# Parts of a layer's opening steps handed from one engine to another, a load split, and the order of work rewritten, in a fused Mamba and expert kernel on 8 cores

## The chip, the cores and the metric

One Trainium2 chip, eight cores. Every core runs the same program on its own data and none waits for another. The metric is the device time of one execution in microseconds (us), on the slowest core. Engines are named as in the profile: PE is TensorE (PEld its weight loads), DVE VectorE, ACT ScalarE, POOL GpSimd, SP SyncE, which here only issues transfers.

## The reference, cut to what matters

```python
xn = layernorm(x)                                   # x: 4 sequences, 256 tokens, 256 channels
xz = rmsnorm(xn, ln1_w) @ in_proj_w.T               # z 2048, xBC 2176, dt 32
xBC = silu(causal_conv(xBC, 4 taps) + conv_b)       # x 2048, B 64, C 64
dt = softplus(dt + dt_bias)
h = exp(A * dt) * h + dt * x * B                    # scan over the tokens
y = rmsnorm((h @ C + D * x) * silu(z)) @ out_proj_w.T
x1 = xn + y
s = x1 + (silu(gate) * up) @ mlp_out_w.T            # gate, up = rmsnorm(x1) @ mlp_in_w.T
g = silu(shared_experts(xn) + top2_of_8_experts(xn))
out = x + s * g
```

## The kernel before

A core owns 128 tokens of one sequence (part OWN) and also takes the 128 tokens ahead of them (part PRE), from which it computes the state that is carried into its own part. Channels are cut into tiles of 128. The x part of the projection is worked in eight units of two tiles (0 to 7) and a unit "bc" of one tile; z in four quads; the experts' gate and up weights in five blocks (`expert_block`).

**Opening.** DVE takes mean and variance of each part (lines 427 to 433), POOL raises the variances to the power of minus one half (line 957, two instructions), DVE subtracts the mean and multiplies by that factor in one instruction per part (line 436), PE transposes both parts (line 1205), and ACT and DVE each copy one half of the transposed tokens out, times ln1 (lines 764 and 441). Then PE projects dt (1018, 1022) and units 0, bc and 1 directly from the loaded weights (1046), and DVE and ACT work dt through a softplus (459 to 492). `cumulate` (1054 to 1056) sums the logarithms of the decays.

**Split units.** Units 2 to 7 are multiplied as a high and a low part, each rounded to the type fp32r: ACT writes `wx_hi` (774), POOL writes `wx_lo` as the difference (929), and PE takes three products (1038 to 1040). The tokens are split likewise: ACT `xrT_hi` (770), POOL `xrT_lo` (924). The weights of x come in five transfers, `WX_CHUNKS`, in one array in memory: (0), (1, bc), (2, 3), (4, 5), (6, 7). SP issues them as chunks 0, 1, 2, 4, 3, all on one queue, with the large weights behind.

**Convolution.** For each unit ACT multiplies the first tap and adds the bias (694), and for units 2 to 7 the last tap into another buffer (697); DVE adds the other taps from the PSUM bank (365); POOL adds the last tap of units 2 to 7 (920, `add_last_tap`); ACT takes the silu (709). Then PE transposes quads of x (1090, `transpose_x`), DVE weighs them (388), DVE scans the decays, which come back from a small array in memory by transfer (381), POOL weighs them (935), and PE multiplies (1106 `carried`, 1116 `heads_out`).

**What sets the order.** Each engine runs a list written out by hand, in order; engines wait for one another through semaphores. The eight PSUM banks are given out by `FILL_ORDER`: a filling of a bank waits until the bank's filling before it has been read. An instruction that waits holds up all that stand behind it on its engine. `load_decays` and `load_carried` wait on SP until both small writes of the decays, which ACT issues (797, 799), have landed.

Of the kernel before, what the change touches and what calls it, by code (L numbers as in the profile page):

```python
# [12 lines left out]
P = 128  # L13
# [38 lines left out]
WX_CHUNKS = ((0,), (1, "bc"), (2, 3), (4, 5), (6, 7))  # L52
# [11 lines left out]
    [(("xr", 0), 0), (("xr", 1), 1), ("dt", 2), (("x", 0), 3), (("x", "bc"), 4), (("x", 1), 5), ("cum", 6), (("x", 2), 7),  # L64
     (("x", 7), 0), (("x", 3), 1), (("x", 4), 2), (("x", 5), 6), (("z", 1), 3), (("x", 6), 5), (("z", 0), 7), (("xt",
     0, PRE), 1), (("xt", 0, OWN), 4), (("g", 0), 2), (("up", 0), 1), ("sb", 4), (("g", 2), 2), (("up", 2), 6),
     ("eye", 1), (("z", 3), 7), (("xt", 1, PRE), 5), (("xt", 1, OWN), 4), (("cy", 0), 3), (("g", 1), 5), (("up", 1),
     4), (("z", 2), 5), (("xt", 2, PRE), 0), (("xt", 2, OWN), 2), (("y", 0), 4), (("cy", 1), 3), (("xt", 3, PRE), 7),
     (("xt", 3, OWN), 6), (("ht", 0), 5), (("cy", 2), 0), (("y", 1), 2), (("cy", 3), 3), (("ht", 1), 7), (("g", 4),
     6), (("up", 4), 5), (("g", 3), 4), (("up", 3), 2), (("y", 2), 6), (("y", 3), 0), (("ht", 2), 4), ("op", 7),  # L70
     (("ht", 3), 2), ("down", 5), ("ssq", 3), (("x1t", 0), 6), (("x1t", 1), 0), (("mg", 0), 2), (("mu", 0), 4),
     (("mg", 1), 3), (("mht", 0), 7), (("mu", 1), 6), (("mht", 1), 0), (("mdown", 0), 5), (("mdown", 1), 2), (("mht",
     2), 3), (("mht", 3), 7)])
# [4 lines left out]
def build(nc, x, wx, wgu, wz, wd, wo, mi, mo, pack_a_in, pack_b_in, pack_c_in, decay_rows, out):  # L78
    with ExitStack() as ctx:
# [130 lines left out]
        names = ("xr_high", "xr_split", "warm_ready", "power_ready", "ones_ready", "stats_step", "var_ready", "rstd_ready", "normed",  # L210
# [34 lines left out]
        def made(ins, name):  # L245
            ins.then_inc(S[name], 1)
# [22 lines left out]
        def _(sp):  # L269
# [55 lines left out]
            load_wx(2)  # L325
            load_wx(4)
            load_wx(3)
            load_gu(2)
            load_wz(0)
            load_gu(0)  # L330
            load_wz(1)
            load_decays(0)
            load_gu(1)
            load_carried()
            load_decays(1)
            load_gu(4)
            load_gu(3)
            load_wo(0)
            load_wo(1)
            load_wd(0)  # L340
            load_wd(1)
            load_mi(0)
# [9 lines left out]
        def _(dve):  # L352
# [69 lines left out]
            def normalise():  # L422
# [180 lines left out]
            factors()  # L603
            place_xr()
            bias_dt()
            negate_dt()
            add_one()
# [3 lines left out]
            finish_dt()  # L611
            log_decay()
            tap(0, 1)
            sigmoid_sum()
            tap(0, 2)
            tap(0, 3)
            tap(1, 1)
            sigmoid()
            best()
            tap(1, 2)  # L620
            tap("bc", 1)
            tap(1, 3)
            tap("bc", 2)
            best_index()
            tap(2, 1)
            tap(2, 2)
            tap(3, 1)
            tap(3, 2)
            best_weight()
            tap("bc", 3)  # L630
            prefix_weight()
            best_masks()
            tap(4, 1)
            tap(4, 2)
            weigh_x(0)
            both_masks()
            tap(5, 1)
            normalise_xn()
            expert_weights()
            tap(5, 2)  # L640
            expert_hidden(0)
            tap(6, 1)
            tap(6, 2)
            scan(0)
            scan(1)
            weigh_x(1)
            tap(7, 1)
            scan(2)
            tap(7, 2)
            expert_hidden(1)  # L650
            scale_carried(0)
            scan(3)
            expert_hidden(2)
            weigh_x(2)
            scale_carried(1)
            weigh_x(3)
            gated(0)
            scan(4)
            gated(1)
            scan(5)  # L660
            scan(6)
            scan(7)
            scale_carried(2)
            expert_hidden(3)
            expert_hidden(4)
            scale_carried(3)
            gated(2)
# [17 lines left out]
        def _(act):  # L685
# [64 lines left out]
            def begin():  # L750
                act.dma_start(x_sb[:, OWN, :], x[OWN]).then_inc(loaded_x[OWN], 16)
                act.dma_start(pack_b[:], pack_b_in).then_inc(loaded_b, 16)
                act.preload_act_table_set("natural_log_exp_and_others")
                act.wait_ge(loaded_b, 16)
                made(act.activation(exp_a, exp_a, ACT.Exp), "exp_a_ready")
                act.wait_ge(loaded_a, 16)
                for k in range(KH):
                    ins = act.activation(wdg_sb[:, k, 0:HEADS], wdg_sb[:, k, 0:HEADS], ACT.Copy, scale=small["ln1"][:, k:k + 1])
                made(ins, "wdg_ready")
# [586 lines left out]
```

## Time and profile before

| | us |
|---|---|
| time, median of 3 runs | 85.05 (84.77 to 85.33) |
| the profiled execution | 84.66 |
| its span, slowest core (6) | 82.8 |
| spans of the eight cores | 82.0 to 82.8 |
| PE busy | 78.1 (94%) |
| DVE, ACT, POOL busy | 57.5, 54.3, 43.7 |

The span runs from the first to the last instruction on the core; 1.86 us of the profiled execution's time lie around it. TensorE's granted clock is full in every slice and on every core. The page's chain of work that ended last is 63% PE. Where a row gives a count, its duration reaches from the first start to the last end of the group.

### The profile page before, as it was taken

How to read it: one execution, taken by the hardware profiler on the slowest of the kernel's cores; microseconds unless marked ns; L12 is line 12 of the kernel's file. 1: busy time of each engine (PE TensorE's matmuls, PEld its weight loads, DVE VectorE, ACT ScalarE, POOL GpSimd, SP SyncE). 2: the span in 40 equal slices, each digit the busy share in tenths (PEclk: the TensorE clock that was granted, in tenths of full speed). 3: DMA queues.
4: the chain of work that ended last, by engine and by line, in shares of the span. 5: the costliest groups of instructions: out<-in, count | busy, mean ns of one | idle time of the engine just before them, and what ended most of it. 6: DMA issues, size and time to landing. Idle time of an engine off the chain costs nothing.

```text
span 82.8 us, 1592 instructions; the slowest of 8 cores (82.0 to 82.8 us)
## 1 busy us (share of the span) xinstructions
PE 78.1 (94%) x504; PEld 64.3 (78%) x504; DVE 57.5 (70%) x134; ACT 54.3 (66%) x125; POOL 43.7 (53%) x41
## 2 busy tenths in 40 slices
PE   5999997999999999999999999999999999999960
PEld 2336885999999666996989886598888888878950
DVE  0355735999799999979998999391544369943040
ACT  1436339959999899985897207999995077715300
POOL 1050508965853605980799789998970200970000
PEclk9999999999999999999999999999999999999999
DMA  0969999999937999999999999999999100000002
GB/s 8 262 159 273 282 317 343 318 349 313 350 143 230 210 282 245 253 210 337 402 335 352 337 344 359 301 337 349 352 333 400 44 0 0 4 8 0 0 0 63
DMA packets 4551, 19.04 MB, mean 230 GB/s; under 512 B 512, under 2 KB 1472, under 8 KB 3520
## 3 DMA queue, kind: packets, MB, share of 16 engines
q1 hardware_dynamic: 4160, 18.64, 71.6%
q10 hardware_dynamic: 384, 0.31, 1.2%
q8 instruction: 4, 0.07, 0.3%
q14 instruction: 3, 0.02, 0.1%
HBM read 18.79 MB, written 0.16 MB: 229 GB/s over the span
## 4 chain that ended last, share of the span: by engine, by line
PE 63%; DMA 10%; ACT 9%; DVE 7%; issue 3%; SPq 3%; ACTq 1%; DVEq 0%
PE bank L1078 15%; DMA wx_sb<-in_wx 10%; PE bank L1135 8%; PE bank L1154 7%; PE bank L1106 5%; PE bank L1116 5%; ACT acc L694 5%; PE bank L1171 5%; PE bank L1067 4%; PE bank L1190 4%; DVE acc L365 4%; PE bank L1090 3%; PE bank L1174 2%; ACT wx_hi L774 2%; PE bank L1126 2%
## 5 line engine op out<-in xcount | busy, mean ns | idle before, releaser
L365 DVE SCALAR_TENSOR_TENSOR acc<-bank,pack_b,acc 128x255 f32<-128x255 f32 (+2 forms) x36 | 15.0, 469 | 2.7 <-ACT acc L694 2.1
L1078 PE MATMUL bank<-wgu_sb,xr 128*128 128x352 f32 x40 | 12.7, 464 | 0.1
L920 POOL TENSOR_TENSOR acc<-acc,last_tap 128x506 f32<-128x506 f32 x6 | 7.6, 1266 | 9.2 <-DVE acc L365 9.2
L1078 PEld LDWEIGHTS bank<-wgu_sb,xr 128*128 128x128 f32 x40 | 7.3, 190 | 3.8 <-DVE acc L365 0.3
L935 POOL TENSOR_TENSOR m<-m,s_own 128x512 f32<-128x512 f32 x8 | 10.0, 1276 | 0.3 <-DVE m L381 0.3
L929 POOL TENSOR_TENSOR wx_lo<-wx_sb,wx_hi 128x512 fp32r<-128x512 f32 x6 | 7.6, 1290 | 4.8 <-ACT wx_hi L774 4.8
L381 DVE TENSOR_TENSOR_SCAN m<-m,bank 128x512 f32<-128x512 f32 x8 | 9.4, 1200 | 0.0
L694 ACT ACTIVATE acc<-bank,pack_b 128x256 f32<-128x256 f32 x16 | 9.0, 572 | 0.0
L1067 PEld LDWEIGHTS bank<-xrT,wz_sb 128*128 128x128 f32 x64 | 7.6, 192 | 0.4
L1067 PE MATMUL bank<-xrT,wz_sb 128*128 128x128 f32 x64 | 7.8, 275 | 0.0
L1135 PE MATMUL bank<-wo_sb,cp 128*128 128x256 f32 x32 | 7.6, 382 | 0.0
L1038 PE MATMUL bank<-xrT_hi,wx_hi 128*128 128x256 f32 x24 | 7.1, 295 | 0.6 <-POOL wx_lo L929 0.6
L1040 PE MATMUL bank<-xrT_hi,wx_lo 128*128 128x256 f32 x24 | 6.8, 282 | 0.0
L1039 PE MATMUL bank<-xrT_lo,wx_hi 128*128 128x256 f32 x24 | 6.7, 281 | 0.0
L733 ACT ACTIVATE wo_sb<-wo_sb,pack_c 128x256 f32<-128x256 f32 x16 | 6.7, 500 | 0.0
L716 ACT ACTIVATE wx_sb<-bank,factor 128x352 f32<-128x352 f32 x5 | 2.8, 552 | 5.9 <-PE bank L1078 5.8
L1196 PE MATMUL bank<-warm 128*128 128x512 bf16 x15 | 5.7, 547 | 1.0 <-POOL warm L951 1.0
L1154 PE MATMUL bank<-wd_sb,xsT 128*128 128x256 f32 (+1 forms) x28 | 6.5, 379 | 0.0
L1135 PEld LDWEIGHTS bank<-wo_sb,cp 128*128 128x128 f32 x32 | 5.8, 190 | 0.7
L697 ACT ACTIVATE last_tap<-bank,pack_b 128x253 f32<-128x253 f32 x12 | 5.9, 491 | 0.0
L1154 PEld LDWEIGHTS bank<-wd_sb,xsT 128*128 128x128 f32 (+1 forms) x28 | 5.2, 190 | 0.7
L1038 PEld LDWEIGHTS bank<-xrT_hi,wx_hi 128*128 128x128 f32 x24 | 4.5, 188 | 1.0 <-issue 0.8
(140 smaller groups left out, 172.8 us busy)
## 6 DMA issues: line engine op xcount, KB each, us to landing
wgu_sb<-in_wgu SPq DMA_DIRECT2D x5, 704.0 KB, 16.4
wz_sb<-in_wz SPq DMA_DIRECT2D x2, 1024.0 KB, 16.6
m<-decay_rows SPq DMA_DIRECT2D x2, 1024.0 KB, 11.1
wo_sb<-in_wo SPq DMA_DIRECT2D x2, 1024.0 KB, 21.0
mi_sb<-in_mi SPq DMA_DIRECT2D x2, 1024.0 KB, 29.4
wd_sb<-in_wd SPq DMA_DIRECT2D x2, 896.0 KB, 25.3
wx_sb<-in_wx SPq DMA_DIRECT2D x3, 512.0 KB, 9.7
cp<-decay_rows SPq DMA_DIRECT2D x2, 512.0 KB, 12.6
```

What stands on the lines that cost most here:

```text
L365: ins = dve.scalar_tensor_tensor(a, pb[:, jj * SEQ:jj * SEQ + SEQ - s], conv_w[:, tile, TAPS - 1 - s:TAPS - s], a, ALU.mult, ALU.add)
L381: made(dve.tensor_tensor_scan(place, place, bank[FILLS["eye"][0]][:, :], 0.0, ALU.mult, ALU.add), "scanned")
L694: ins = act.activation(conv_place(unit, jj), pb[:, jj * SEQ:jj * SEQ + SEQ], ACT.Identity, bias=conv_b[:, tile:tile + 1], scale=conv_w[:, ...
L920: made(pool.tensor_tensor(place, place, last_tap_place(unit)[:, :, TAPS - 1:SEQ], ALU.add), "last_tap_ready")
L929: pool.tensor_tensor(wx_lo[:, n, :], wx_sb[:, WX_AT[unit]:WX_AT[unit] + WX_SIZE[unit]], wx_hi[:, n, :].bitcast(F32), ALU.subtract).then_in ...
L935: made(pool.tensor_tensor(m[:, d, :, :], m[:, d, :, :], s_own[:].unsqueeze(1).to_broadcast([P, 4, P]), ALU.mult), "m_ready")
L1038: pe.matmul(pb[:, at], hi[:, k, cols], xrT_hi[:, k, :], start=(k == 0), stop=False)
L1040: ins = pe.matmul(pb[:, at], lo[:, k, cols], xrT_hi[:, k, :], start=False, stop=(k == KH - 1))
L1067: ins = pe.matmul(pb[:, n * P:n * P + P], wz_sb[:, k, j * P:j * P + P], xrT[:, k, P:SEQ], start=(k == 0), stop=(k == KH - 1))
L1078: ins = pe.matmul(pb[:, 0:BLK], xrawT[:, k, :], w[:, gu, k, :], start=(k == 0), stop=(k == KH - 1))
L1135: ins = pe.matmul(pb[:, 0:HID], g[:, q, n * P:n * P + P], wo_sb[:, j, :], start=(j == 0), stop=(j == CT - 1))
L1154: ins = pe.matmul(pb[:, 0:HID], hT[0:size, t, :], wd_sb[0:size, t, :], start=(t == 0), stop=(t == FT - 1))
```

## The change

It touches five things.

1. **Normalisation.** DVE subtracts the mean of each part before it waits for the power, and afterwards multiplies only PRE. ACT multiplies OWN (`scale_own`). PE's OWN transposes wait for ACT.
2. **Small pieces.** The exponential of `a_log` moves from ACT's opening to behind the high part of unit 2 (`exp_of_a`). The weights of dt for the raw tokens are multiplied by ln1 on POOL (`weigh_dt`, two instructions) and no longer on ACT.
3. **Low parts.** `xrT_lo` and the `wx_lo` of unit 2 go from POOL to DVE, between `finish_dt` and `log_decay`.
4. **Transfers.** `WX_CHUNKS` becomes (0), (1, bc), (2), (3, 4, 5), (6, 7). SP issues chunks 0, 1, then pack_c, chunks 2 and 3, both halves of z, blocks 0 and 1 of the experts, chunk 4, and only then the decays.
5. **Order.** The lists of all engines and the banks are new. On PE unit 2 goes ahead of `cumulate`, and units 6 and 7 go far back.

```diff
-WX_CHUNKS = ((0,), (1, "bc"), (2, 3), (4, 5), (6, 7))
+WX_CHUNKS = ((0,), (1, "bc"), (2,), (3, 4, 5), (6, 7))
...
             load_wx(2)
+            load_wx(3)
+            load_wz(0)
+            load_wz(1)
+            load_gu(0)
+            load_gu(1)
             load_wx(4)
-            load_wx(3)
+            load_decays(0)
+            load_carried()
             load_gu(2)
...
+                for i in (PRE, OWN):
+                    made(dve.tensor_scalar(xr[:, i, :], x_sb[:, i, :], mean_var[:, i, 0:1], None, ALU.subtract), "centred")
                 reached(dve, "rstd_ready")
-                for i in (PRE, OWN):
-                    made(dve.tensor_scalar(xr[:, i, :], x_sb[:, i, :], mean_var[:, i, 0:1], rstd3[:, i:i + 1], ALU.subtract, ALU.mult), "normed")
+                reached(dve, "centred")
+                made(dve.tensor_scalar(xr[:, PRE, :], xr[:, PRE, :], rstd3[:, PRE:PRE + 1], None, ALU.mult), "normed")
...
+            def low_xr():
+                reached(dve, "xr_high")
+                made(dve.tensor_tensor(xrT_lo[:], xrT[:], xrT_hi[:].bitcast(F32), ALU.subtract), "xr_split")
+
+            def low_part_wx(unit):
+                dve.wait_ge(high_wx[unit], 1)
+                n = X_SPLIT.index(unit)
+                dve.tensor_tensor(wx_lo[:, n, :], wx_sb[:, WX_AT[unit]:WX_AT[unit] + WX_SIZE[unit]], wx_hi[:, n, :].bitcast(F32),
+                                  ALU.subtract).then_inc(split_wx[unit], 1)
...
+            def scale_own():
+                reached(act, "centred", 2)
+                reached(act, "rstd_ready")
+                made(act.activation(xr[:, OWN, :], xr[:, OWN, :], ACT.Copy, scale=rstd3[:, OWN:OWN + 1]), "own_normed")
...
-                reached(pe, "normed", part + 1)
+                reached(pe, ("normed", "own_normed")[part])
```

The new lists, from the start to where the prediction stops walking them:

```text
DVE   normalise, place_xr, bias_dt, factors, negate_dt, normalise_xn, add_one, rounding, correction, corrected_log,
      finish_dt, low_xr, low_part_wx(2), log_decay, sigmoid_sum, tap(0,1), sigmoid, tap(0,2), tap(1,1..3), best,
      tap(bc,1), tap(0,3), best_index, tap(bc,2), tap(2,1), prefix_weight, tap(2,2), tap(bc,3), best_weight,
      tap(3,1), tap(3,2), best_masks, both_masks, tap(4,1), tap(4,2), weigh_x(0), expert_weights, tap(5,1), tap(5,2),
      expert_hidden(1), scan(0), scan(1), weigh_x(1), scan(2), weigh_x(2), scan(3), ...
ACT   begin, scale_own, place_xr, softplus_exp, high_xr, score_exp, softplus_log, high 2, exp_of_a, first_tap(0),
      high 3, high 4, high 5, first_tap(1), first_tap(bc), decays, first_tap(2), first_tap(3), silu_conv(0), (1), (bc), (2),
      first_tap(4), silu_conv(3), silu_z(1), high 7, first_tap(5), ...
POOL  fill_warm, rstd, weigh_dt, low 3, low 5, low 4, add_last_tap(2), add_last_tap(3), low 7, add_last_tap(4), (5), low 6, ...
PE    transposes, dt, x0, x1, bc, x2, cumulate, x3, x5, x4, z0, z3, transpose_x(0), z1, expert_block(1), z2,
      expert_block(0), transpose_x(1), match_bc, x6, transpose_x(2), carried(0), x7, carried(1), carried(2), heads_out(0),
      expert_block(2), hidden_t(0), heads_out(1), expert_block(3), hidden_t(1), transpose_x(3), expert_block(4),
      carried(3), heads_out(2), hidden_t(3), hidden_t(2), project_out(0), heads_out(3), project_out(1), ...
```

## Rows read from the trace of the kernel before

**Rows 1.** Chain of waits that ended last: start us, us, what; its first transfer.
```profile
3.06 8.63 DMA wx_sb<-in_wx
```

**Rows 2.** Timeline, 4.7 to 11.3 us: start us, us, engine, line, operation [idle before it].
```profile
4.78 1.23 POOL L957 TENSOR_TENSOR rstd<-var,power 128x2 f32<-128x2 f32 x2 [3.84 <-DVE var L433]
...
5.53 0.74 DVE L436 TENSOR_SCALAR xr<-x_sb,mean_var,rstd 128x256 f32<-128x256 f32 x2 [0.85 <-POOL rstd L957]
...
11.02 0.23 DVE L492 SCALAR_TENSOR_TENSOR lnu<-dt,pack_b 128x64 f32<-128x64 f32 x1
```

**Rows 3.** Timeline, 11.7 to 21.5 us, around the split units.
```profile
11.72 0.63 ACT L774 ACTIVATE wx_hi<-wx_sb 128x512 fp32r<-128x512 f32 x1 [1.48 <-DMA wx_sb<-in_wx]
...
12.38 0.41 PEld L1054 LDWEIGHTS bank<-lnu,pack_c 128*128 128x128 f32 x2
12.43 1.27 POOL L929 TENSOR_TENSOR wx_lo<-wx_sb,wx_hi 128x512 fp32r<-128x512 f32 x1 [3.07 <-ACT wx_hi L774]
...
13.94 0.36 PE L1038 MATMUL bank<-xrT_hi,wx_hi 128*128 128x256 f32 x1 [0.60 <-POOL wx_lo L929]
...
15.53 0.36 PE L1038 MATMUL bank<-xrT_hi,wx_hi 128*128 128x256 f32 x1
...
21.44 1.95 PE L1067 MATMUL bank<-xrT,wz_sb 128*128 128x128 f32 x16
```

**Rows 4.** Transfers: count, KB each, median us to landing; all five of x's weights.
```profile
wx_sb<-in_wx SPq DMA_DIRECT2D x3, 512.0 KB, 9.7
...
pack_c<-in_pack_c SPq DMA_DIRECT2D x1, 149.5 KB, 7.1
...
DMA to landing us min/median/max: 5.2/8.6/10.5
```

**Rows 5.** DVE, groups by shape: count, us busy, mean ns of one, idle before.
```profile
L565 DVE TENSOR_TENSOR mi_lo<-mi_sb,mi_hi 128x1024 fp32r<-128x1024 f32 x4 | 4.7, 1219 | 0.0
```

**Rows 6.** Timeline of POOL and DVE, 13.9 to 17.6 us.
```profile
13.95 2.54 POOL L929 TENSOR_TENSOR wx_lo<-wx_sb,wx_hi 128x512 fp32r<-128x512 f32 x2 [0.26 <-ACT wx_hi L774]
...
14.19 1.07 DVE L504 TENSOR_SCALAR score<-score 128x8 f32<-128x8 f32 x1
...
15.18 2.42 DVE L365 SCALAR_TENSOR_TENSOR acc<-bank,pack_b,acc 128x254 f32<-128x254 f32 x6
```

**Rows 7.** Timeline of ACT: behind its two decay issues, and its second table load.
```profile
17.58 0.20 ACT L800 ACTIVATE carry<-bank 128x32 f32<-128x32 f32 x1 [1.06 <-issue]
...
22.11 1.28 ACT L709 ACT_TABLE_LOAD   x1
```

**Rows 8.** Chain of waits: how far ACT and PE advance with each kind of work.
```profile
19.12 0.46 ACT acc L694
19.57 0.36 ACT last_tap L697
19.94 0.52 ACT wx_hi L774
...
39.33 1.78 PE bank L1067 x16
...
44.10 0.87 PE bank L1090 x8
...
48.41 0.44 PE bank L1126 x4
48.85 4.74 PE bank L1078 x16
...
55.48 0.59 PE bank L1126 x4
```

**Rows 9.** SP's first read of the decays: its issue, and its time to landing.
```profile
23.09 0.33 SPq L289 DMA_DIRECT2D m<-decay_rows  x1
...
m<-decay_rows SPq DMA_DIRECT2D x1, 1024.0 KB, 7.9
```

**Rows 10.** The page's GB/s in 40 slices of 2.07 us.
```profile
GB/s 8 262 159 273 282 317 343 318 349 313 350 143 230 210 282 245 253 210 337 402 335 352 337 344 359 301 337 349 352 333 400 44 0 0 4 8 0 0 0 63
```

More of the change, by code:

```diff
@@ L635, in _ @@
             weigh_x(0)
[L636 removed]
+            expert_weights()
             tap(5, 1)
[L638 to L639 removed]
             tap(5, 2)
[L641 to L643 removed]
+            expert_hidden(1)
             scan(0)
@@ L753, in begin, with exp_of_a @@
                 act.preload_act_table_set("natural_log_exp_and_others")
+            def scale_own():
+                reached(act, "centred", 2)
+                reached(act, "rstd_ready")
+                made(act.activation(xr[:, OWN, :], xr[:, OWN, :], ACT.Copy, scale=rstd3[:, OWN:OWN + 1]), "own_normed")
+            def exp_of_a():
                 act.wait_ge(loaded_b, 16)
                 made(act.activation(exp_a, exp_a, ACT.Exp), "exp_a_ready")
[L756 to L759, printed above, removed]
             def place_xr():
@@ L858, in _ @@
             first_tap(2)
-            high_part_wx(6)
             first_tap(3)
             silu_conv(0)
-            first_tap(4)
             silu_conv(1)
             silu_conv("bc")
+            silu_conv(2)
+            first_tap(4)
+            silu_conv(3)
+            silu_z(1)
+            high_part_wx(7)
             first_tap(5)
-            gate_silu(0)
-            first_tap(6)
+            place_eye()
             silu_z(0)
-            place_eye()
-            silu_conv(2)
-            silu_conv(3)
@@ L872, in _ @@
-            place_bc()
-            silu_z(1)
-            first_tap(7)
-            scale_x(0)
-            gate_silu(1)
-            silu_conv(4)
-            silu_conv(5)
-            gate_silu(2)
-            silu_conv(6)
-            silu_conv(7)
-            silu_z(3)
-            silu_z(2)
+            gate_silu(1)
+            high_part_wx(6)
+            silu_conv(4)
+            silu_z(3)
+            scale_x(0)
+            place_bc()
+            silu_conv(5)
             scale_x(1)
@@ L885, in _ @@
             scale_x(2)
+            first_tap(6)
+            silu_z(2)
+            gate_silu(0)
+            first_tap(7)
+            silu_conv(6)
+            gate_silu(2)
+            silu_conv(7)
+            gate_silu(3)
+            square(0)
             hidden_t(0)
+            square(1)
             gate_silu(4)
-            square(0)
-            scale_x(3)
-            gate_silu(3)
-            hidden_t(1)
             scale_out(0)
             scale_out(1)
-            square(1)
+            scale_x(3)
@@ L920, in add_last_tap, with weigh_dt @@
                 made(pool.tensor_tensor(place, place, last_tap_place(unit)[:, :, TAPS - 1:SEQ], ALU.add), "last_tap_ready")
-            def low_xr():
-                reached(pool, "xr_high")
-                made(pool.tensor_tensor(xrT_lo[:], xrT[:], xrT_hi[:].bitcast(F32), ALU.subtract), "xr_split")
+            def weigh_dt():
+                pool.wait_ge(loaded_b, 16)
+                pool.wait_ge(loaded_a, 16)
+                for k in range(KH):
+                    w = wdg_sb[:, k, 0:HEADS]
+                    ins = pool.tensor_tensor(w, w, small["ln1"][:, k:k + 1].to_broadcast([P, HEADS]), ALU.mult)
+                made(ins, "wdg_ready")
             def low_part_wx(unit):
@@ L994, in _ @@
             add_dx(1)
+            add_last_tap(6)
+            add_last_tap(7)
             gate(pool, 0)
+            gate(pool, 1)
             weigh_decays(4)
             weigh_decays(5)
+            add_dx(2)
             weigh_decays(6)
             weigh_decays(7)
-            add_dx(2)
-            gate(pool, 1)
             gate(pool, 2)
```

177 lines of the change are left out of this document (88 added, 89 removed).

## The prediction

> **What bounds the kernel now.** I read the table of engines first: PE is busy for 78.1 of 82.8 us, so a gain has to come from time in which PE stands still, or from before it starts. The chain of waits says where such time is. It begins with a transfer of x's weights that lands at 11.7 us [rows 1], goes through ACT and DVE, and is PE's own work without a break in its second half (63% of the span in all). Behind PE's last piece come DVE's last four instructions and the store, which the change leaves alone. The list of waits has one wait of PE after the opening, 0.60 us on `wx_lo`. The timeline shows how it arises [rows 3]: chunk (2, 3) lands, ACT starts the high part of unit 2 at 11.72, POOL its low part at 12.43 (0.71 later), PE the unit at 13.94 (1.51 later); PE had begun `cumulate` at 12.38 and was through at 13.34. The second split unit (unit 7) starts at 15.53.
>
> So what can be won is that 0.60 us, and whatever the opening gives. Both together are about 1% of 85.
>
> **The opening.** POOL's power starts at 4.78, DVE's normalisation at 5.53 as the first of the two powers is there, and its two parts take 0.74 together, to 6.27 [rows 2]. In the changed kernel both subtractions (0.74 too, the same shape with one operation fewer) start behind the variance at about 4.7 and end at 5.4, ahead of the power: hidden. PRE's multiplication stays on DVE and ends at about 5.9, as now, since no row shows a faster one; ACT's part, 256 columns, is priced at 0.46 by its nearest row, a first tap of 256 columns [rows 8], and ends at 6.0 in place of 6.27. PE transposes PRE first, at the same time as before, and finds OWN ready. Gain: between 0 and 0.3 us, and I take 0.05, as PRE still sets the start. `weigh_dt` on POOL fits in the time until the raw tokens are transposed, and ACT's removed work stood in idle time.
>
> The subtractions now run beside POOL's power. A TENSOR_SCALAR of DVE whose operands lie in SBUF can be held by POOL: L504, on 8 elements, took 1.07 us beside POOL's L929 and ended as that did (14.19 + 1.07 = 15.26; 13.95 + 1.27 = 15.22) [rows 6]. The other way round, a power held until both subtractions are through would start at 5.4 and cost up to 0.6 us. L436, on 256 elements, ran from 5.53 beside POOL's second power (which ends at 6.01) at 0.37 a part [rows 2], so I take 0 and keep 0.6 as the bound.
>
> **Unit 2 ahead of `cumulate`.** DVE reaches log_decay at 11.02 now [rows 2]. The low parts come ahead of it, two subtractions of 512 elements at half of 1219 ns each [rows 5], 1.2 us: both done at 12.3, given the high part. That has chunk (2) at about 10.7: pack_c ahead of it lands at 2.6 + 7.1 = 9.7 [rows 4] and the 512 KB behind at 11.7 [rows 1], so half of them lie halfway. PE is through with bc at 12.38 [rows 3] and starts unit 2 at about 12.5, where it had started `cumulate`. A split unit takes 1.50 (five from 13.94 to 21.44) [rows 3], so `cumulate` starts at 14.0 and, at its 0.96 (12.38 to 13.34), ends at 14.95.
>
> **Unit 3 is late next.** Its chunk is now (3, 4, 5), 768 KB. The bytes that must land up to its end are those of (2, 3) and (6, 7) in the kernel before, and the second of these landed at 3.06 + 0.43 + 9.7 = 13.2 [rows 1, 4] (0.43 is what an issue takes; 9.7 is the middle one of the three of 512 KB). ACT's high part of unit 3 can't start earlier. With the same steps as unit 2 has now, 0.71 and 1.51 [rows 3], PE starts unit 3 at 13.22 + 2.22 = 15.44. PE stands still from 14.95 on: 0.5 us. At 15.44 it has done exactly what it had done at 15.53 before (dt, three plain units, `cumulate`, one split unit). **The wait is moved by one unit, not removed, and the step is worth 0.09 us.** It also swallows what the opening gives or loses, up to the 0.5 us of that wait. This is the heart of the forecast: 0.09 us of gain for items 1 to 4. Units 5 and 4 follow at POOL's 1.27 each against PE's 1.50, with no wait.
>
> **The first tight place behind it.** Unit 4 ends at 15.44 + 4.5 = 19.95. z0, z3, transpose_x(0), z1 take 1.78, 1.78, 0.87 and 1.78 [rows 8]: to 26.2. The gates of block 1 take half of 2.37, with its 0.1 of entry to 27.5, and then `up 1` needs bank 5, which ACT frees with `silu_z(1)`. ACT: `decays` ends as before at 17.6 [rows 7], since high 3, 4, 5, `first_tap(1)` and (bc) from 13.22 take 3 x 0.52 + 3 x 0.46, to 16.15, where it stood before too. first_tap(2) and (3) are four pairs of 0.46 + 0.36 [rows 8], to 20.9; table load 1.28 [rows 7], to 22.2; five silus of about 0.5 and first_tap(4), 1.64, to 26.2. `silu_conv(3)` then needs POOL's last tap of unit 3, this needs DVE's `tap(3,2)`. DVE starts unit 1's taps behind `first_tap(1)` at 15.9; 19 instructions of taps of 0.39 each (six in 2.42) [rows 6] and 0.7 us of small ones bring it to `tap(3,2)`'s end at 24.0. But `best_weight` stands ahead of `tap(3,1)`, and POOL's `add_last_tap(2)` (1.27) runs just then, from 22.1 to 23.4. If its conversion of 8 numbers is held as L504 was, the taps end at 25.1, POOL at 26.5, `silu_conv(3)` starts 0.3 late, `silu_z(1)` ends at 27.7 and PE waits 0.2 us. Not held: 0. The nearest row, L504 [rows 6], says held; I take 0.2. The Trainium skill, "SBUF — State Buffer", section "Who interferes with whom", says the same of casts by name: whichever of the two starts first keeps the shared port pair for its whole instruction, and the other is blocked. By that page the term is 0.2, and 0 if casts were exempt.
>
> **The rest of PE's list.** I walked PE's banks and DVE's, ACT's and POOL's lists against one another to the end with durations as above. Everything else comes at least 0.1 us before PE wants it: x6 needs low 6 at 34.1 + 0.2, PE is there at 34.9; x7's bank is free at 37.5, wanted at 38.2; `carried(2)`'s at 39.9, wanted at 40.5. The queue up to the decays holds the same bytes in all, and ACT writes the decays when it did, so what `scan(0)` reads lands at 23.1 + 7.9 = 31.0 as now [rows 9]; it is wanted at 32.1. The loads of the later weights wait for x7 at 39.8, when the queue still holds some 4 us of transfers. The tail has the same steps in another order. One thing costs: `heads_out` now stands alone four times, not three. What follows it is dearer: four transposes took 0.59 behind it [rows 8] and 0.44 otherwise [rows 8]. One more such exit is 0.15 us.
>
> **Sum.** -0.09 + 0.2 + 0.15 = +0.26 on the profiled execution's 84.66 (82.8 of span, 1.86 around it): 84.9. That execution lies 0.4 under the median of 85.05, so on the scale of the runs it is **85.3**.
>
> **Rivals.**
> - *The wait on unit 3 isn't there* (chance 0.19). A smaller transfer ahead, and the queue less full, may let (3, 4, 5) land by 12.7. Then the 0.5 us go, and 0.1 of the opening shows: 85.3 - 0.6 = 84.7, without the 0.2 and 0.15 it is 84.3, and with the opening's bound of 0.3 in place of 0.1 it is 84.1. Against it: the bytes ahead are the same, and the rate in that stretch, 282 to 343 GB/s, was that of a full queue [rows 10].
> - *The chunk (3, 4, 5) lands later than its bytes say* (0.17), the slower side. In the kernel before the slices up to 14.5 us had moved 3.4 MB [rows 10], and the transfers that had landed by 14.6 (3.06 + 1.0 + 10.5, the last of the three of 512 KB, whose landing is the longest of x's [rows 4]) add up to 2.9 MB: half a megabyte of later transfers goes ahead of the end of an earlier one. Now a larger transfer, with the first megabyte of z on its heels where a smaller one of x stood, may land at 14.0. PE's wait on unit 3 is then 1.3 us, and high 3, 4, 5 hold up `first_tap(1)`, `decays` and all of ACT's list by the same 0.8, so nothing is made up: 85.3 + 0.8 = 86.1. It decides from a landing at 13.8 on (85.9). Against it: (2, 3), (6, 7) and (4, 5) landed 1.5 us apart, at 11.7, 13.2 and 14.7, as even as their sizes. The Trainium skill, "DMA: Bandwidth & Descriptors", section "Queues, rings and completion order", says that a transfer's data pieces carry no barrier, and that its semaphore goes up only after all earlier writes of each of its engines; by that rule a landing trails the bytes, and the half megabyte agrees.
> - *A bank of the late units isn't free in time* (0.06). Units 6 and 7 are computed some 14 us later and wait for the scans; their slack is 0.7 us. A lateness of 1.5 us on DVE would cost PE some 0.8: about 86.
> - The forecast: 0.58.
>
> **How the numbers follow.** About 1% (0.85 us) is what a measurement here can tell from none. Faster by that needs 84.2: only the first rival with every small loss absent and the opening at its bound, 0.12. Slower by it starts at 85.9: the second rival and a third of the last, 0.19. The rest, 0.69, is the same within 1%. The forecast's own range is 84.9 to 85.6 (the 0.2 and 0.15 absent, or the bound of the power's hold in excess of the wait). For 8 in 10 it reaches to the first rival's 84.1 and the second's 86.1.
>
> **What would show it.** Right: ACT's high part of unit 3 idle until a transfer at 13.2; PE starting unit 2 at 12.5 and unit 3 at 15.4 with a wait of about 0.5 between `cumulate` and it; a CAST of about 1 us at 22.4. Wrong: unit 3 before 15.0; a wait of PE on a bank at 38 us; high 3 starting after 13.6.

## The result, and the profile after

| | before | after |
|---|---|---|
| time, median of 14 runs each on the same chip (us) | 85.08 | 86.30 |
| ratio after to before, 95% interval | | 1.0127 (1.0092 to 1.0162) |
| the profiled execution | 84.66 | 86.47 |
| spans of the eight cores | 82.0 to 82.8 | 82.9 to 84.7 |

The two medians lie 1.22 us apart. The ratio compares only executions in the faster of two states that both kernels fall into, and by it the kernel became 1.1 us slower (0.0127 x 85.08 = 1.08). First the page of the changed kernel (busy time of each engine, then the chain that ended last by engine):

```profile
PE 77.9 (92%) x504; PEld 64.0 (76%) x504; DVE 59.6 (70%) x137; ACT 54.0 (64%) x124; POOL 41.9 (49%) x41
...
PE 42%; DVE 19%; DMA 11%; issue 11%; POOL 7%; ACT 3%; SPq 3%; DVEq 0%; ACTq 0%; POOLq 0%
```

PE has as much work as before, and 1.9 us more span around it on the slowest core. The list of waits of PE, core 3 (engine, line, waited for: us, times, longest), says where it stood still:

```profile
PE bank L1060 <- POOL wx_lo L952: 1.2, 2, 0.9
PE bank L1218 <- POOL warm L974: 1.0, 1, 1.0
PE bank L1203 <- DVE acc L602: 0.7, 1, 0.7
PE bank L1227 <- DVE xr L438: 0.4, 1, 0.4
```

The wait on `warm` is the start's and was there before; that on `xr`, in the opening, comes and goes from core to core in both kernels. Before there was one wait on `wx_lo`, 0.60 us [rows 3]; now there are two, and one on `acc` close to the end.

**Opening.** Timeline of core 3, 4.4 to 5.9 us, the counterpart of [rows 2]:

```profile
4.40 0.61 DVE L435 TENSOR_SCALAR xr<-x_sb,mean_var 128x256 f32<-128x256 f32 x2
4.58 1.25 POOL L980 TENSOR_TENSOR rstd<-var,power 128x2 f32<-128x2 f32 x2 [3.64 <-DVE var L433]
5.35 0.35 DVE L438 TENSOR_SCALAR xr<-xr,rstd 128x256 f32<-128x256 f32 x1 [0.34 <-POOL rstd L980]
5.42 0.51 ACT L772 ACTIVATE xr<-xr,rstd 128x256 f32<-128x256 f32 x1 [2.47 <-POOL rstd L980]
```

Both subtractions lie beside the power, which takes 1.25 us as before (1.23) and is not held.

**Split units.** The same timeline, 10.3 to 15.5 us, the counterpart of [rows 3]:

```profile
10.38 0.63 ACT L791 ACTIVATE wx_hi<-wx_sb 128x512 fp32r<-128x512 f32 x1 [0.41 <-DMA wx_sb<-in_wx]
...
11.08 0.69 DVE L464 TENSOR_TENSOR wx_lo<-wx_sb,wx_hi 128x512 fp32r<-128x512 f32 x1
...
12.13 0.47 PE L1060 MATMUL bank<-xrT_hi,wx_hi 128*128 128x256 f32 x1
...
13.16 1.67 ACT L791 ACTIVATE wx_hi<-wx_sb 128x512 fp32r<-128x512 f32 x3 [1.11 <-DMA wx_sb<-in_wx]
...
13.87 2.51 POOL L952 TENSOR_TENSOR wx_lo<-wx_sb,wx_hi 128x512 fp32r<-128x512 f32 x2 [7.65 <-ACT wx_hi L791]
...
15.42 0.36 PE L1060 MATMUL bank<-xrT_hi,wx_hi 128*128 128x256 f32 x1 [0.92 <-POOL wx_lo L952]
```

Unit 2 starts 1.8 us earlier than the 13.94 of before; then ACT stands until the three-unit transfer has landed at 13.16, and the second split unit starts at 15.42, against 15.53 before. The wait is moved and not removed.

**Small operations beside POOL.** DVE's and POOL's timelines, core 3; the three rows of DVE have eight numbers in a partition:

```profile
22.21 1.07 DVE L533 CAST top_f<-top_i 128x8 f32<-128x8 uint32 x1
...
24.96 1.30 DVE L540 SCALAR_TENSOR_TENSOR mask<-pack_c,top_f,score 128x8 f32<-128x8 f32 x1
...
29.26 1.24 DVE L549 SCALAR_TENSOR_TENSOR mask<-mask,weights,factor 128x8 f32<-128x8 f32 x1
```
```profile
21.98 1.27 POOL L939 TENSOR_TENSOR acc<-acc,last_tap 128x506 f32<-128x506 f32 x1 [4.35 <-DVE acc L365]
24.98 1.26 POOL L939 TENSOR_TENSOR acc<-acc,last_tap 128x506 f32<-128x506 f32 x1 [1.73 <-DVE acc L365]
...
29.21 1.26 POOL L939 TENSOR_TENSOR acc<-acc,last_tap 128x506 f32<-128x506 f32 x1
...
33.36 1.27 POOL L952 TENSOR_TENSOR wx_lo<-wx_sb,wx_hi 128x512 fp32r<-128x512 f32 x1
```

Three operations that need 0.2 us each end with POOL's tap beside them (22.21 + 1.07 = 23.28; 21.98 + 1.27 = 23.25). POOL comes late to the low part of unit 6 (33.36, to 34.63), and PE waits there (its timeline):

```profile
34.88 0.36 PE L1060 MATMUL bank<-xrT_hi,wx_hi 128*128 128x256 f32 x1 [0.32 <-POOL wx_lo L952]
```

**Tail.** POOL raises the second norm's variance to its power (line 988, before 965) while DVE writes low parts of the last weights (577, before 565). First the changed kernel, core 3, 68 to 76 us, then the kernel before, core 6:

```profile
68.30 2.35 DVE L577 TENSOR_TENSOR mi_lo<-mi_sb,mi_hi 128x1024 fp32r<-128x1024 f32 x2
...
70.63 2.35 DVE L577 TENSOR_TENSOR mi_lo<-mi_sb,mi_hi 128x1024 fp32r<-128x1024 f32 x2
...
70.80 2.59 POOL L988 TENSOR_TENSOR norms<-norms,power 128x1 f32<-128x1 f32 x1 [5.09 <-DVE norms L594]
...
73.42 0.69 ACT L854 ACTIVATE acc<-bank,norms 128x512 f32<-128x512 f32 x1 [2.91 <-POOL norms L988]
...
75.26 0.63 PE L1203 MATMUL bank<-pack_a,acc 128*128 128x128 f32 x4 [0.65 <-DVE acc L602]
```
```profile
70.14 2.40 DVE L565 TENSOR_TENSOR mi_lo<-mi_sb,mi_hi 128x1024 fp32r<-128x1024 f32 x2
...
70.23 1.05 ACT L828 ACTIVATE mi_hi<-mi_sb 128x1024 fp32r<-128x1024 f32 x1
70.31 1.46 POOL L965 TENSOR_TENSOR norms<-norms,power 128x1 f32<-128x1 f32 x1 [5.08 <-DVE norms L582]
...
71.80 0.69 ACT L837 ACTIVATE acc<-bank,norms 128x512 f32<-128x512 f32 x1 [0.52 <-POOL norms L965]
```

The power has one number in a partition. Both times it ends 0.4 us behind an end of a low part: before behind the third (70.14 + 1.22 = 71.36; 70.31 + 1.46 = 71.77), on this core behind the fourth (72.98; 73.39). ACT's first scaling starts 1.6 us later than before, 1.1 of it by the longer power, and PE waits 0.65 for `acc`. In the changed kernel cores 3, 4 and 6 show 2.59, the others 1.45; before, all eight show 1.45. The three are the three longest spans: 84.7, 84.0 and 84.6, against 82.9 to 83.4. Before, DVE's third and fourth low part lie 0.05 us apart (a pair of 2.40 where back to back is 2.35), since the fourth waits for a high part that ACT begins at 70.23; after, ACT's high parts are done early, as `silu_experts`, which stood ahead of the last of them, now stands behind `mlp_silu(1)`.

**End.** DVE's last instructions (core 3 after, then core 6 before): a multiplication and an addition for each half.

```profile
81.01 0.29 DVE L610 TENSOR_TENSOR x_state<-bank,xr 128x128 f32<-128x128 f32 x1 [2.75 <-PE bank L1212]
81.33 0.29 DVE L612 TENSOR_TENSOR x_state<-x_state 128x128 f32<-128x128 f32 x1
81.83 0.29 DVE L610 TENSOR_TENSOR x_state<-bank,xr 128x128 f32<-128x128 f32 x1 [0.20 <-issue]
```
```profile
79.65 0.29 DVE L598 TENSOR_TENSOR x_state<-bank,xr 128x128 f32<-128x128 f32 x1 [2.95 <-PE bank L1190]
79.98 0.29 DVE L600 TENSOR_TENSOR x_state<-x_state 128x128 f32<-128x128 f32 x1
80.19 0.28 DVE L598 TENSOR_TENSOR x_state<-bank,xr 128x128 f32<-128x128 f32 x1
```

The second multiplication starts 0.82 us behind the first, before 0.54, and it waits for nothing but its issue. All cores show it. What follows grew too: from there to the end of the span it is 2.75 us as a mean over the cores, before 2.60.

### The profile page after: what moved, and what is told of

It reads as the page before. It is cut to its first block, busy times and chain, and to the rows that moved or that the text cites. A ratio compares the mean times of both kernels' runs of the same rounds, so it can differ in the third digit from the quotient of the medians.

```text
span 84.7 us, 1597 instructions; the slowest of 8 cores (82.9 to 84.7 us)
## 1 busy us (share of the span) xinstructions
PE 77.9 (92%) x504; PEld 64.0 (76%) x504; DVE 59.6 (70%) x137; ACT 54.0 (64%) x124; POOL 41.9 (49%) x41
## 4 chain that ended last, share of the span: by engine, by line
PE 42%; DVE 19%; DMA 11%; issue 11%; POOL 7%; ACT 3%; SPq 3%; DVEq 0%; ACTq 0%; POOLq 0%
DMA wx_sb<-in_wx 11%; DVE acc L365 10%; PE bank L1100 9%; PE bank L1157 7%; PE bank L1138 5%; PE bank L1128 4%; PE bank L1212 4%; POOL norms L988 3%; PE bank L1112 2%; PE bank L1176 2%; PE bank L1148 2%; SPq L273 2%; POOL acc L939 1%; DVE mask L540 1%; POOL wx_lo L952 1%
## 5 line engine op out<-in xcount | busy, mean ns | idle before, releaser
L952 POOL TENSOR_TENSOR wx_lo<-wx_sb,wx_hi 128x512 fp32r<-128x512 f32 x5 | 6.3, 1276 | 9.4 <-ACT wx_hi L791 9.4
L723 ACT ACTIVATE xsT<-acc 128x512 f32<-128x512 f32 x8 | 5.0, 634 | 2.9 <-POOL acc L939 2.9
L1218 PE MATMUL bank<-warm 128*128 128x512 bf16 x15 | 5.1, 500 | 1.0 <-POOL warm L974 1.0
```

Of the source, the lines that this page charges most:

```text
L952: pool.tensor_tensor(wx_lo[:, n, :], wx_sb[:, WX_AT[unit]:WX_AT[unit] + WX_SIZE[unit]], wx_hi[:, n, :].bitcast(F32), ALU.subtract).then_in ...
```

## The experiments

The readings above name four places. The table gives them for each kernel, as means over the eight cores of its one profiled execution (us). The first number counts from the start of the span, each of the others from the instruction named before it to the next; all are read from each core's trace. The kernels e1 to e4 aren't in it: their chip granted only about 0.97 of the full clock, so of them only ratios, waits and comparisons with one another are used; nor are those named f_, whose chip granted some cores 0.96 and others 1. Ratios are to the kernel before on the same chip.

| kernel | second split unit starts | to the first MLP product | to DVE's first result multiplication | to its second | to the end | power held on | ratio (95%) |
|---|---|---|---|---|---|---|---|
| before | 15.12 | 54.00 | 10.09 | 0.54 | 2.60 | 0 of 8 | 1 |
| after | 15.07 | 54.55 | 10.43 | 0.82 | 2.75 | 3 | 1.0127 (1.0092, 1.0162) |
| c1, after again | 15.13 | 54.58 | 10.23 | 0.82 | 2.73 | 1 | 1.0124 (1.0079, 1.0168) |
| e11, after, experts' silu back | 14.99 | 54.57 | 10.11 | 0.82 | 2.71 | 0 | 1.0095 (1.0062, 1.0129) |
| e12, before, silu late | 15.40 | 53.94 | 10.16 | 0.53 | 2.60 | 1 | 1.0019 (0.9996, 1.0042) |
| e5, after, small steps early | 15.33 | 54.41 | 10.12 | 0.82 | 2.73 | 0 | 1.0095 (1.0061, 1.0130) |
| e8, e1 + e3 + e5 | 14.86 | 54.08 | 10.11 | 0.82 | 2.70 | 0 | 1.0011 (0.9977, 1.0045) |
| e6, after, norm as before | 15.43 | 54.50 | 10.33 | 0.53 | 3.05 | 2 | 1.0129 (1.0075, 1.0184) |
| e10, e8, norm as before | 15.05 | 54.11 | 10.12 | 0.53 | 3.15 | 0 | 1.0028 (1.0001, 1.0056) |

From before to after: -0.05, +0.55, +0.34, +0.28 and +0.15, together +1.27; for c1, which is the same kernel, +0.01, +0.58, +0.14, +0.28 and +0.13, together +1.14. By the ratios the loss is 1.1 in both. These are means over cores, while the time is that of the slowest core (1.9 us longer in this pair of executions), so they show where the loss lies and not its size to a tenth.

**The held power.** e1 and e11 (the same edit on two chips) take the move of `silu_experts` out of the changed kernel; e2 and e12 put it alone into the kernel before.

```diff
# e1, e11: on the changed kernel
             high_part_mi(1, 0)
+            silu_experts()
             high_part_mi(1, 1)
...
-            silu_experts()
# e2, e12: on the kernel before
-            silu_experts()
             high_part_mi(1, 1)
...
             mlp_silu(1)
+            silu_experts()
```

> The changed kernel with one ACT step put back: silu_experts runs ahead of the last high part of the MLP's weights (high_part_mi(1, 1)) again, as in the kernel before. My theory: in the changed kernel DVE runs the low parts of block 1 back to back (2.35 us for two), because nothing delays ACT's last high part, and POOL's power for the second norm, which starts just then, is held through one of them on five cores (1.45 us) and through both on three (2.59 us). With the step back, DVE has a gap of some 0.05 us between the two (2.40 us), the power gets in on all eight cores (1.45 us), spans fall to 83.0 to 83.5, and the time to 85.3 to 85.5, a ratio of 1.003 to 1.006 to the kernel before. Rival: the 2.59 us comes from where cores stand, not from ACT's order (cores are up to 0.8 us apart); then two to four cores still show 2.59 and the ratio stays at 1.012.

> The kernel before with silu_experts moved behind mlp_silu(1), as in the changed kernel, and nothing else. Theory: the gap between DVE's last two low parts closes, and on some cores POOL's power is held through both (2.59 us in place of 1.46), so that PE waits for the gated hidden units there: 0.6 to 1.1 us on those cores, a ratio of 1.005 to 1.012. Rival: the order of ACT alone does nothing here, the power stays at 1.46 on all eight cores and the ratio within 0.3% of 1.

> The kernel of e1_silu_back again (the changed kernel with silu_experts ahead of the last high part), on a chip where the granted clock is full. Theory: the power of the second norm takes 1.45 us on all eight cores, and the ratio to the kernel before is 1.004 to 1.008, where the changed kernel had 1.0127 and 1.0124. Rival: no change, 1.011 to 1.014.

> The kernel of e2_before_silu_late again (the kernel before with silu_experts moved behind mlp_silu(1)). Theory: one to four cores show the power at 2.59 us, and the ratio is 1.004 to 1.010. Rival: at 1.46 us on all cores and a ratio within 0.2% of 1.

Measured: e1 1.0041 (1.0008 to 1.0075), e2 1.0033 (0.9989 to 1.0076); e11 and e12 as in the table. The hold went and came as expected, but e2, e11 and e12 moved the time by less than expected. Timelines of e11 (core 6), with the gap restored, and of e12 (core 4), where the edit alone brings the hold into the kernel before:

```profile
70.66 2.40 DVE L577 TENSOR_TENSOR mi_lo<-mi_sb,mi_hi 128x1024 fp32r<-128x1024 f32 x2
...
70.74 1.06 ACT L845 ACTIVATE mi_hi<-mi_sb 128x1024 fp32r<-128x1024 f32 x1
70.82 1.46 POOL L988 TENSOR_TENSOR norms<-norms,power 128x1 f32<-128x1 f32 x1 [5.08 <-DVE norms L594]
```
```profile
70.20 2.35 DVE L565 TENSOR_TENSOR mi_lo<-mi_sb,mi_hi 128x1024 fp32r<-128x1024 f32 x2
70.36 2.59 POOL L965 TENSOR_TENSOR norms<-norms,power 128x1 f32<-128x1 f32 x1 [5.09 <-DVE norms L582]
```

Over the 17 profiled executions of this study: with `silu_experts` late (8 of them) the power was held on 9 of 64 cores, with it early (9) on 0 of 72. So the move causes the hold, but only on some cores: back to back, DVE leaves POOL a chance that it usually takes. On a core that has it the hold is dear: in after and c1 it is 10.11 to 10.13 us from the first MLP product to DVE's first multiplication without it and 10.95 to 11.02 with it. In the median of the runs it is worth less, as not every execution has it (those of e5 and f_after_3, with `silu_experts` late, don't): about 0.25 us (1.0124 against 1.0095 in the changed kernel, on two chips, with intervals that overlap) or 0.16 (1.0019 alone, whose interval holds 1). Most of the loss lies elsewhere.

**The chunk.** e3 sends unit 3 in a transfer of its own, (2), (3), (4, 5), (6, 7); e4 cuts (2, 3) of the kernel before into (2), (3).

```diff
# e3
-WX_CHUNKS = ((0,), (1, "bc"), (2,), (3, 4, 5), (6, 7))
+WX_CHUNKS = ((0,), (1, "bc"), (2,), (3,), (4, 5), (6, 7))
# e4
-WX_CHUNKS = ((0,), (1, "bc"), (2, 3), (4, 5), (6, 7))
+WX_CHUNKS = ((0,), (1, "bc"), (2,), (3,), (4, 5), (6, 7))
```

> The changed kernel with the chunk (3, 4, 5) cut into (3) and (4, 5), issued in the same order, so six transfers of x's weights. The forecast's theory: PE waits 0.9 us for unit 3 only because its 768 KB land at 13.2; a chunk of 256 KB behind chunk (2) lands at 11.5 to 11.8, ACT's high part follows first_tap(0) at 12.1, POOL's low part ends at 14.1, and PE starts unit 3 right behind cumulate, at 14.5 in place of 15.42. PE's gain there is 0.9 us, of which 0.5 to 0.9 reaches the end: a ratio of 1.002 to 1.007 to the kernel before, where the power of the second norm is held as often as in the changed kernel. Rival: the queue behind is late by the same, or DVE and ACT can't follow, and PE waits again at a bank at 26 to 30 us: ratio 1.010 to 1.013.

> The kernel before with its chunk (2, 3) cut into (2) and (3), all else the same. Theory, that a wait of PE on late data moves to the next unit: chunk (2) lands at 10.5, its low part is done before PE has finished cumulate, and the 0.60 us wait there goes; but unit 7 still needs the chunk (6, 7), which lands at 13.2, so PE stands still ahead of it instead and starts it at 15.4 to 15.5, as before. Ratio within 0.3% of 1. Rival, that the split by itself is worth what it looks: 0.6 us, a ratio of 0.993.

In both the units keep their order in the queue. e3: 1.0013 (0.9973 to 1.0053), where e1, which differs from the changed kernel in another place, had 1.0041 on that chip; these can't be told apart. No core of e3 has PE wait on `wx_lo`. Core 7: `cumulate`'s last row, then unit 3:

```profile
14.96 0.41 PE L1079 MATMUL bank<-pack_c,lnu 128*32 128x128 f32 x2
...
15.30 0.39 PE L1061 MATMUL bank<-xrT_hi,wx_hi 128*128 128x256 f32 x1
```

e4 has no ratio, so what the split is worth by itself stays open; its timeline (core 4) shows the wait go on its way. Unit 2 follows `cumulate` at 13.36 without a wait, and the next transfer lands at 13.10, for 0.33 us of wait ahead of the next unit:

```profile
13.10 1.15 ACT L775 ACTIVATE wx_hi<-wx_sb 128x512 fp32r<-128x512 f32 x2 [0.99 <-DMA wx_sb<-in_wx]
...
15.38 0.36 PE L1039 MATMUL bank<-xrT_hi,wx_hi 128*128 128x256 f32 x1 [0.33 <-POOL wx_lo L930]
```

So unit 3's wait is that of a landing, and it goes when fewer bytes share a semaphore with unit 3. It differs from core to core: in the changed kernel 0 to 0.92 us with a mean of 0.32, and the wait of before 0 to 0.60 with a mean of 0.24.

**Small steps, and all together.** c1 is the changed kernel unaltered. e5 takes `best_weight`, `best_masks`, `both_masks` and `expert_weights` ahead of `tap(2,2)`, where POOL rests. e8 is e1, e3 and e5 in one.

```diff
# e5
             prefix_weight()
+            best_weight()
+            best_masks()
+            both_masks()
+            expert_weights()
             tap(2, 2)
...
-            best_weight()
...
-            best_masks()
-            both_masks()
...
-            expert_weights()
```

> The changed kernel itself, for a ratio on the same chip as the three kernels beside it. Expected: 1.009 to 1.016 to the kernel before; POOL's power of the second norm at 2.59 us on one to four cores.

> The changed kernel with four small DVE steps of the routing (best_weight, best_masks, both_masks, expert_weights) run ahead of tap(2, 2), where POOL has nothing to do, in place of three places where POOL's add_last_tap runs beside them. Theory: in the changed kernel three of these instructions are held by POOL (a CAST at 1.07 us, masks at 1.30 and 1.24 us, all on 8 numbers), 3.0 us of DVE; they fall to 0.15 to 0.25 us each, the taps of units 3, 4 and 5 end earlier, and the two waits of PE behind them go (0.4 us at the bank of up 1, 0.2 to 0.3 us at unit 6's low part): 0.5 us, a ratio of 1.003 to 1.009 where the changed kernel has 1.012. Rival: these waits are PE's slack, given back by others; then the ratio is the changed kernel's own within 0.2%.

> The changed kernel with three edits together: silu_experts ahead of the last high part, the chunk (3, 4, 5) cut into (3) and (4, 5), and the small routing steps ahead of tap(2, 2). If the three losses are separate, 0.5 to 0.9 us (the power held twice), 0.5 to 0.9 us (unit 3) and 0.3 to 0.5 us (held small steps) come off: a ratio of 0.990 to 0.998 to the kernel before. Rival: PE, ahead by a microsecond at 16 us, meets a DVE or POOL that isn't, and waits at the banks of units 6 and 7: ratio 1.000 to 1.006.

DVE's timeline of e5 (core 5): the held operations are gone, and DVE stands still instead.

```profile
21.03 0.17 DVE L533 CAST top_f<-top_i 128x8 f32<-128x8 uint32 x1
...
26.71 1.65 DVE L365 SCALAR_TENSOR_TENSOR acc<-bank,pack_b,acc 128x255 f32<-128x255 f32 x4 [1.84 <-ACT last_tap L711]
```

PE's wait ahead of unit 6 is 0.27 to 0.34 us on every core of after, c1 and e11, and neither e5 nor e8 has it on any: the held operations cause it. But e5's stretch to the MLP is shorter by only 0.17 than c1's, and as the second split unit began 0.20 later there, nothing is won by the clock. ACT is late too: it had waited for the chunk. e3 has the mirror image: ACT early, and DVE's CAST still held (1.07 us at 21.39). With both cured, e8 gives back nearly the whole stretch (54.08 against 54.00), and starts the second split unit 0.27 earlier than before. The first MLP product comes 0.03 later in e5 than in c1, 0.20 earlier in e3 than in e1 (at the lower clock of that chip), and 0.77 earlier in e8 than in c1: more than both alone. The reading that fits all three is that ACT's and DVE's lists are late side by side; which of their steps then holds up PE isn't shown.

e8's time is that of the kernel before, as its rival had it, and not below it, as the theory had. By the table what is left are the losses at DVE's end: -0.27 + 0.08 + 0.02 + 0.28 + 0.11 = +0.22, in a ratio of +0.09 us (-0.20 to +0.38).

**The normalisation.** e6 puts it back as before in the changed kernel, e10 in e8.

```diff
                 reached(dve, "rstd_ready")
+                for i in (PRE, OWN):
+                    made(dve.tensor_scalar(xr[:, i, :], x_sb[:, i, :], mean_var[:, i, 0:1], rstd3[:, i:i + 1], ALU.subtract, ALU.mult), "normed")
...
-            scale_own()
```

> The changed kernel with the normalisation as in the kernel before: DVE subtracts and multiplies in one instruction per part after the power, ACT does not multiply OWN. The forecast's theory: whatever this part gives, up to 0.3 us at the transposes, goes into the wait of PE for unit 3, which ends with a transfer; PE starts unit 3 at 15.4 in either case, and the ratio is the changed kernel's own within 0.2%. Rival: the opening counts, and taking it back costs 0.2 to 0.4 us.

> The kernel of e8_all (silu_experts ahead, chunk (3) for itself, routing steps ahead of tap(2, 2)) with the normalisation as before. By the theory that the gap at the end of DVE's list is a matter of how long its program is, the 0.28 us go as they did in e6_norm_back: a ratio of 0.996 to 0.999 to the kernel before, where e8_all had 1.0011. Against it stands what the opening gives once PE doesn't wait for unit 3: 0 to 0.1 us lost. Rival: the opening is worth 0.2 us or more now that nothing swallows it, and the ratio is 1.001 to 1.003.

e6 stayed with the changed kernel, as expected. For e10 the ratio came out on the side of its rival, that the opening is worth 0.2 us or more. The traces say otherwise. e10's first split unit does start 0.19 later than e8's (12.75 against 12.56, means), but these are single executions on two chips, and the cores show it to be scatter. From DVE's last variance instruction to PE's first product from the weights of x, the shortest of the eight cores took 3.42 to 3.43 us in every profiled kernel with the new form, and 3.50 to 3.51 in every one with the old; the longer ones, up to 4.3, occur with both forms, where PE's transposes start late. So the opening is worth 0.08 us.

The gap at DVE's end is gone in both, 0.53 in place of 0.82. But the end isn't earlier: from the second multiplication to the end of the span it is now 3.05 and 3.15 us, where c1 and e8 have 2.73 and 2.70.

**The gap at the end.** Up to here every kernel with the new normalisation had it. VectorE has 137 recorded instructions in these, 136 with the old form put back, 134 in the kernel before. e9 (six one-column memsets at DVE's start in the kernel before: 140) asked whether the length of the list is enough; then f_before_3 (137), f_before_4 (138) and f_after_3 (the changed kernel with three more: 140).

```diff
                 made(dve.memset(ones[:], 1.0), "ones_ready")
+                for n in range(4):
+                    dve.memset(carry[:, n:n + 1], 0.0)
```

> The kernel before with six one-column memsets added at the start of DVE's list, where it waits for x anyway. It measures the gap between DVE's first and second multiplication of the result, at the very end: 0.54 us in the kernel before, 0.82 in the changed one, on every core, with nothing in the trace that it waits for; with the normalisation as before (two DVE instructions fewer than the changed kernel) it was 0.54 to 0.58. Theory: the gap hangs on where DVE's program stands, since the changed one is longer; then six instructions more bring 0.28 us at some place near the end of DVE's list here too, 0.82 us in all, and a ratio of 1.003. Rival: it hangs on what the changed kernel does in its tail (PE's order, ACT's order); then the gap stays 0.54.

> The kernel before with three one-column memsets of VectorE at its start (into a tile that is written again later), so that VectorE has 137 recorded instructions, as the changed kernel has; its other two ends had 134 and 140. Theory (place of the last instructions in VectorE's own stream): the second result multiplication starts about 0.8 us after the first at the end, with about 0.2 us put down to issue, as in every run with 137; that is 0.3 us more than before, ratio near 1.0035. Rival (it is the changed form of the opening, not the number of instructions): the two start 0.5 to 0.6 us apart, ratio 1.000.

> The kernel before with four such memsets, 138 recorded instructions of VectorE. Theory of the place: the stall moves by one instruction, so it lies between the first addition and the first multiplication, or is shorter by what the engine fetched meanwhile; the start of the second multiplication lies 0.6 to 0.8 us after the first. Rival: 0.5 to 0.55 us and no idle time between the four last instructions.

> The changed kernel with three such memsets, 140 recorded instructions of VectorE. Theory of the place: the stall of 0.3 us between the first addition and the second multiplication is gone or is about 0.1 us one instruction earlier, as in the kernel before with 140; the multiplications start 0.55 to 0.6 us apart. Rival (the changed form of the opening makes it): 0.8 us apart, as in the changed kernel.

e9: 1.0003 (0.9982 to 1.0023), 0.62 apart, where 0.82 was expected. f_before_3 has 0.54, against its theory, at the same number of 137; its ratio, 1.0154 (0.9787 to 1.0521), says nothing. But one instruction more does it. DVE's timelines of f_before_4 (core 6) and f_after_3 (core 0):

```profile
81.86 0.29 DVE L602 TENSOR_TENSOR x_state<-x_state 128x128 f32<-128x128 f32 x1
82.35 0.29 DVE L600 TENSOR_TENSOR x_state<-bank,xr 128x128 f32<-128x128 f32 x1 [0.20 <-issue]
```
```profile
81.04 0.29 DVE L612 TENSOR_TENSOR x_state<-bank,xr 128x128 f32<-128x128 f32 x1 [3.12 <-PE bank L1214]
81.37 0.29 DVE L614 TENSOR_TENSOR x_state<-x_state 128x128 f32<-128x128 f32 x1
81.58 0.28 DVE L612 TENSOR_TENSOR x_state<-bank,xr 128x128 f32<-128x128 f32 x1
```

On all eight cores of f_before_4 the stall stands where the changed kernel has it, with the old opening; on all eight of f_after_3 it isn't there, with the new one. There DVE begins the first multiplication 0.37 later behind its last `acc` (3.12, after 2.75), so three more instructions move the stall two places ahead and don't remove it. In e9 the first addition stands 0.41 behind the multiplication, not 0.33: a small one between the two.

The counts above leave out what the sequencer records for itself, such as waits that stand alone. With these the kernels fall into line. The last column is the start of a packet of 8 KB that the profile calls "instruction"; all times are us behind DVE's first multiplication, the end as a mean over the cores.

| VectorE's records, all | kernels | second multiplication | end of the span | the packet |
|---|---|---|---|---|
| 187 | before, e2, e4, e12 | 0.54 | 3.13 to 3.19 | behind the span |
| 189 | e6, e10 | 0.54 | 3.58, 3.68 | 1.51 to 1.96 |
| 190 | f_before_3 | 0.54 | 3.55 | 1.48 to 1.96 |
| 191 | after, c1, e1, e3, e5, e8, e11, f_before_4 | 0.82 | 3.51 to 3.56 | 1.44 to 1.92 |
| 193 | e9 | 0.62 | 3.30 | 1.03 to 1.07 |
| 194 | f_after_3 | 0.54 (0.37 lost ahead of the first) | 3.17 | 0.63 to 0.68 |

The page counts such packets of this queue inside the span, the same on all eight cores: three in the four kernels with 187, four in all others. Before, then after:

```profile
q14 instruction: 3, 0.02, 0.1%
```
```profile
q14 instruction: 4, 0.03, 0.2%
```

So the stall is tied to the place of an instruction in DVE's stream and not to what the opening computes, and f_before_4 and the changed kernel have the same place. Where DVE shows a stall, the earliest packets start 0.62 to 0.63 behind the instruction that was late (1.44 behind 0.82; 1.03 behind 0.41; 0.63 behind 0). At 189 and 190 DVE's last four instructions stand as in the kernel before, but the two halves of the store land at 2.55 to 2.57 and 3.15 to 3.28 in place of 2.20 and 2.74, and the end is as late as with the stall. That the packet brings DVE's next instructions, and that its fetch makes both the stall and the late landings, fits all six rows but is a reading.

## Why the prediction missed

The forecast was 85.3 (84.1 to 86.1); it came out at 86.3.

- **The opening** went as written: subtractions hidden, the power not held, PRE's multiplication 0.35 and ACT's part 0.51 for a priced 0.46. It was taken at 0.05 and is worth 0.08.
- **Unit 2 ahead of `cumulate`, unit 3 next.** The heart of the forecast was right: high 3 from 13.16 (forecast 13.2), unit 2 at 12.13 (12.5; mean over the cores 12.40), unit 3 at 15.42 (15.44). Its worth was put at -0.09 and is -0.05 in after and +0.01 in c1, less than one execution differs from another. The wait is longer than the 0.5 on this core, 0.92, as unit 2 came earlier. The rivals on this transfer, absent wait and landing at 14.0, both fell; e3 shows what the first would have been.
- **The tight place behind it.** That POOL's tap holds the CAST was right, 1.07 us at 22.21 as at [rows 6]; two more of the same kind, 1.30 and 1.24, were not named. PE's weight loads do wait for the bank of up 1, 0.4 us, but in e5, where nothing is held, longer (0.55 to 0.57 on all eight cores), and the kernel before has such a wait too (0.3). So the holds don't set this wait. Their price appears at low 6, which the prediction had ready at 34.3 with PE there at 34.9, and which was there at 34.63 and cost PE 0.3. The extra exit of `heads_out`, 0.15, isn't to be seen: e8 has the same list, and its stretch is longer by 0.08. Forecast 0.35 for the stretch, measured 0.55 (c1 0.58): too small by 0.2, and wrong in its parts.
- **The step that failed** is the part on the rest, priced at nothing in two sentences: "The tail has the same steps in another order", and, of DVE's last four instructions and the store, "which the change leaves alone". In it lie the 0.34 of the held power (2.59 for 1.45 us on three of eight cores), the 0.28 of the gap and the 0.15 behind it, together 0.77 of the 1.27 us lost, as means over the cores of one execution. In c1 it is 0.55 of 1.14, and over the runs the hold weighs about 0.25 (c1 against e11). The prediction knew the hold, gave it a bound in the opening and let it go in the tail, where a longer DVE row, two low parts in a row [rows 5], stood beside a shorter one of POOL that PE's end depended on. It also didn't ask what a move of ACT's work there would do to the 0.05 us between DVE's rows. For the gap at the end it had no row to read it from.
- **The chances.** Slower by over 1% had 0.19, for a late chunk and a late bank. It came, by neither.

The Trainium skill, "SBUF — State Buffer", section "Who interferes with whom", says that a DVE instruction with two SBUF inputs contends with a GpSimd one that reads SBUF, that the shared port pair is an exclusive lock, and that issue order decides who blocks. The low part and the power are such a pair, and the trace agrees: the power ends 0.4 us behind an end of a low part, at 1.45 or at 2.59, never between. Between two low parts back to back either of the two can come first: POOL did on 55 of 64 cores, DVE on 9.

## What to carry to other kernels

When a transfer is cut so that its first part lands early, ask which unit is next and how many bytes share its semaphore: the wait goes there. When two engines are late side by side, one cure alone can measure nothing, as e5 did here, so try them together before either is dropped. A tail in which a short instruction of POOL must pass between long ones of DVE is a place of its own, even if the change only moves ACT's work around it: find there what is ready how much ahead, on every core and not on the profiled one alone. And a gap that is gone is won only if what stands behind it comes earlier: measure to the end of the span.

## What the runs showed that was not expected

- DVE's two low parts back to back leave POOL's instruction of one number through on 55 of 64 cores and hold it for a second one (1.22 us) on 9; with a gap between them, 0.05 us on 64 cores and about 0.7 on 8, it came through on all 72.
- DVE operations on eight numbers last 1.07 to 1.30 us beside POOL's tap and 0.17 to 0.23 without it.
- With 189 or more of VectorE's records instead of 187, a fourth 8 KB packet of instructions falls inside the span. By where it falls, the program's end comes 0.17 to 0.55 us later, by a stall of DVE or by a later landing of the store.
